# The value products moved ahead of the transposed scores, in every step of a gated cross-attention kernel

### Which function is being tuned?

```python
# B, S, DM = 4, 256, 256; H, K, DC, DQ, R = 16, 128, 64, 192, 64
xn    = layernorm(x)
q_hk  = (xn @ Wq.T).reshape(b, s, H, K)
q_big = einsum('bshk,hkq->bshq', q_hk, w_kc_q)
kv_rope = kv_c * cos[None] + rotate_half(kv_c) * sin[None]
q_r   = einsum('bshq,hqr->bhsr', q_big, W_qr)
k_r   = einsum('bld,hdr->bhlr', kv_rope, W_kr)
attn  = softmax(einsum('bhsr,bhlr->bhsl', q_r, k_r), axis=-1)
ctx_c = einsum('bhsl,bld->bhsd', attn, kv_rope)
out   = einsum('bhsd,hkd->bshk', ctx_c, w_kc_kv).reshape(b, s, H * K) @ Wo.T
x = x + tanh(g_xattn[0]) * out
x = x + tanh(g_ffn[0]) * (layernorm(x) @ (weight * scale_weight[:, None]).T + bias)
```

### Which lines change?

The products of values(p, b - 2), or of values(p - 1, b + 2) in a pair's first two steps, are put ahead of scores_t(p, b); they stood at the end of the step. The wait for the values themselves (once, in step 2) moves with them. The program of no other engine changes.

```diff
@@ -902,6 +902,12 @@
                     if isinstance(p, int) and p == NP - 1 and b == B - 1:
                         pe.wait_ge(nlo_set, NP)
                         turn_context(0, 4, NP)
+                    if isinstance(p, int) and p == 0 and b == 2:
+                        pe.wait_ge(v_set, 1)
+                    if b >= 2:
+                        values(p, b - 2)
+                    elif not isinstance(p, int) or p > 0:
+                        values(p - 1, b + 2)
                     if not (isinstance(p, int) and p == 0 and b == 1):
                         scores_t(p, b)
                     if opening:
@@ -923,12 +929,6 @@
                     elif b == 1 or b > 1 and is_at_most(p, NP - 3):
                         wait(pe, max_set, 2 * (4 * p + b + 2) + 1)
                         (None, fold_n, fold_1, fold_2)[b](p if b == 1 else p + 2)
-                    if isinstance(p, int) and p == 0 and b == 2:
-                        pe.wait_ge(v_set, 1)
-                    if b >= 2:
-                        values(p, b - 2)
-                    elif not isinstance(p, int) or p > 0:
-                        values(p - 1, b + 2)
                     if isinstance(p, int) and p == NP - 1 and b == B - 2:
                         pe.wait_ge(mxt_set, STEPS)
                         turn_context(0, 0, 4)
```

### What did one profiled run look like?

How to read it: one execution, slowest core, us unless ns; L and a number is a source line. 1 busy time by engine, 2 the same in 40 slices (tenths; PEclk the granted TensorE clock), 3 DMA queues, 4 the chain that set the end, 5 groups by cost and what they waited for, 6 DMA issues and landing times.

```text
span 184.3 us, 4628 instructions
## 1 busy us (share of the span) xinstructions
PE 170.6 (93%) x1768; PEld 148.1 (80%) x1768; DVE 135.4 (73%) x313; ACT 125.6 (68%) x241; POOL 79.0 (43%) x50
## 2 busy tenths in 40 slices
PE   0999987999999999999999999999999999999993
PEld 0677855977987888797798788878777999999992
DVE  4766978759777876976987687697874487777863
ACT  3359887887887889788788788978879633333410
POOL 0052004664456554466545656447649411111220
PEclk9999999999999999999999999999999999999998
DMA  5994323432552344243154231223100000000003
GB/s 170 362 278 137 99 63 79 115 92 49 126 145 51 100 111 114 52 138 93 43 134 119 81 100 42 48 41 93 44 17 4 0 0 28 32 28 30 4 0 114
DMA packets 10134, 15.56 MB, mean 84 GB/s; under 512 B 1537, under 2 KB 4865, under 8 KB 10113
## 3 DMA queue, kind: packets, MB, share of 16 engines
q1 hardware_dynamic: 10112, 15.28, 30.2%
HBM read 9.96 MB, written 1.05 MB: 60 GB/s over the span
## 4 chain that ended last, share of the span: by engine, by line
PE 66%; DVE 14%; ACT 8%; DMA 6%; issue 3%; SPq 0%; DVEq 0%; ACTq 0%
PE ps_a L712 16%; PE ps_t L712 15%; PE ps_s L712 15%; PE ps_c L712 14%; DVE mx L551 6%; DMA f1w<-w_f_dram 6%; DVE q_hl L544 5%; PE ps_s L789 3%; ACT q_hl L351 2%; DVE m_lo L498 2%; ACT m_hi L340 1%; PE ps_t L815 1%; PE ps_s L815 1%; ACT p_hi L408 1%; PE ps_t L956 1%
## 5 line engine op out<-in xcount | busy, mean ns | idle before, releaser
L316 POOL TENSOR_TENSOR p_lo<-p_f,p_hi 128x1024 f16<-128x1024 f32 x32 | 68.4, 2141 | 54.1 <-ACT p_hi L408 47.1
L551 DVE TENSOR_REDUCE mx<-ps_s 128x2 f32<-128x512 f32 x64 | 43.5, 690 | 8.7 <-PE ps_s L712 6.7
L393 ACT ACTIVATE p_f<-ps_t 128x1024 f32<-128x1024 f32 x32 | 32.7, 1023 | 8.8 <-PE ps_t L712 8.7
L408 ACT ACTIVATE p_hi<-ps_t 128x1024 f16<-128x1024 f32 x32 | 32.7, 1022 | 0.0
L544 DVE TENSOR_TENSOR q_hl<-ps_a,q_hl 64x256 fp32r<-64x256 f32 x64 | 27.1, 423 | 3.3 <-ACT q_hl L351 1.9
L712 PEld LDWEIGHTS ps_c<-v_hi,p_hi 128*128 128x128 f16 x256 | 23.6, 98 | 6.4 <-issue 3.6
L712 PE MATMUL ps_s<-k_hi,q_hl 128*128 128x256 f32 x128 | 26.9, 294 | 1.4 <-DVE m_lo L498 0.3
L351 ACT ACTIVATE q_hl<-ps_a 64x256 fp32r<-64x256 f32 x64 | 24.1, 376 | 5.9 <-PE ps_a L712 5.5
L712 PE MATMUL ps_c<-v_hi,p_hi 128*128 128x65 f16 x256 | 27.0, 196 | 0.2 <-DVE cx L561 0.2
L712 PE MATMUL ps_c<-v_lo,p_hi 128*128 128x64 f16 x256 | 26.7, 193 | 0.0
L712 PE MATMUL ps_c<-v_hi,p_lo 128*128 128x65 f16 x256 | 26.7, 193 | 0.0
(11 more groups left out here) (111 smaller groups left out, 361.6 us busy)
## 6 DMA issues: line engine op xcount, KB each, us to landing
q_hm<-q_hl SPq DMA_DIRECT2D x32, 128.0 KB, 2.3
wo<-w_o_dram SPq DMA_DIRECT2D x8, 320.0 KB, 3.0
f1w<-w_f_dram SPq DMA_DIRECT2D x8, 288.0 KB, 3.0
wq<-w_q_dram SPq DMA_DIRECT2D x8, 256.0 KB, 3.3
out_dram<-y SPq DMA_DIRECT2D x8, 128.0 KB, 1.7
kvr<-kv_rope_dram SPq DMA_DIRECT2D x1, 640.0 KB, 5.2
x_sb<-x_rows_dram SPq DMA_DIRECT2D x2, 256.0 KB, 3.5
wkr<-w_kr_dram SPq DMA_DIRECT2D x8, 64.0 KB, 2.0
```

The lines of the kernel that those rows point to most:

```text
L316: nc.gpsimd.tensor_tensor(p_lo[:, b].rearrange("p j h s -> p (j h s)"), p_f32[:, b % 2, :], p_hi[:, b].rearrange("p j h s -> p (j h s)"), ...
L393: nc.scalar.activation(p_f32[:, b % 2, :], scores_t, ACT.Exp)
L408: nc.scalar.activation(p_hi[:, b].rearrange("p j h s -> p (j h s)"), scores_t, ACT.Exp).then_inc(phi_set, 1)
L551: nc.vector.tensor_reduce(mx[:, b, 2 * h:2 * h + 2], ps_s[:, h, :].rearrange("p (c l) -> p c l", c=SC), AX_X, ALU.max).then_inc(max_set, 1)
```

### How long did it take before?

| what | before |
|---|---|
| time, median of 3 | 186.79 us |
| profiled execution: its own time, its span | 186.31 us, 184.3 us |
| PE busy | 170.6 us (93%) |
| VectorE (DVE) busy | 135.4 us (73%) |
| ScalarE (ACT) busy | 125.6 us (68%) |
| GpSimd (POOL) busy | 79.0 us (43%) |
| mean granted TensorE clock | 0.996 |
| chain that ended last | PE 66%, DVE 14%, ACT 8%, DMA 6% |

### Faster or slower?

Slower: a run takes 8.2% more time than it did.

The changed kernel takes 201.88 us (median of 4 runs, 201.24 to 203.4), against 187.03 us for the kernel before (median of 4 runs, 186.3 to 191.79). The ratio, 1.082 with a 95% interval from 1.0729 to 1.0911, compares fast runs alone and leaves out the slow one of 191.79 us. It is 15 us slower, where 5 were forecast, and the time lies outside the range. The profiled execution took 201.31 us with a span of 199.5 us, at a mean granted clock of 0.997 (0.996 before), so the clock has no part in it.

The account below looks back on a forecast made before the run. TensorE was taken as all but never idle, the other engines closely behind. Seven pairs at 0.8 us (5.6 us) plus 0.4 us for the last, on 186.8 us, gave 192.8, lowered to 192.0 us for overlapping waits; range 188.0 to 196.0.

Parts of the forecast that it names:

- 0.4 us at the end: Last pair: transposed scores come later and no products cover the wait for their exponentials, some 0.4 us added.
- The step that failed: Sum of a pair's losses: later exponentials in step b = 0 and values waiting for contexts, 0.8 us per pair.
- waits for the context before: Around the fold of n: values come early while VectorE writes the context before them last, another 0.4 us per pair.
- ScalarE's path: Step b = 0: exponentials 0.75 us later delay copies of queries and folded matrix, then the maxima, about 0.4 us per pair.
- The rival: VectorE's waits for value products vanish, ScalarE's pauses never reach the maxima, TensorE loses only waits: 185.3 us; chance of faster 0.07.

### Why the prediction fell short: the cover of one maximum, and two paths close together

The forecast was slower, 192.0 us, from 0.8 us in each of seven pairs and 0.4 us at the end. The direction was right; the changed kernel took 201.88 us, out of the range of 188 to 196, and the loss was about three times the one forecast.

**The main cause, stated outright.** The value products (0.75 us of TensorE) used to run between the h = 0 scores (one head of a pair, made to take their maxima) and the turn of the maxima (their transposition on TensorE), beside the VectorE maximum of those scores. From scores to turn the loop takes 1.18 to 1.19 us by itself (in step b = 1 after the change, 99.20 to 100.39), and TensorE had 1.66 to 1.82 us of work there before. Moved ahead of the transposed scores, the same 0.75 us lie in the chain, and in the gap only the fold is left. Per middle pair (a pair of heads makes four steps, b = 0 to 3) that is 0.75 + 1.19 - 1.66 = 0.28 us in step b = 1, 0.11 us in b = 2 and 0.27 us in b = 3, 0.66 us together, the largest single part of the 1.74 us by which a middle pair grew (15.43 to 17.17 us). It was shown apart by putting the value products after the transposed scores but still ahead of the h = 0 scores: the exponentials were as early as before, and the kernel still took 194.23 us against 186.66, half of the loss. With that maximum shortened by 0.27 us, steps b = 1 and b = 3 of the changed kernel gained 0.27 and 0.33 us, where in the kernel before neither gained anything.

**The step that failed** is the list of what a pair loses. It had two terms, later exponentials that reach the maxima in step b = 0, and waits for the context before. The forecast followed the delay of the transposed scores to ScalarE, let the maxima matter in step b = 0 alone, and put what the value products had been covering where they stood at nothing, without a reason. In the trace before, the maximum (92.03 us) starts beside them (92.06) and the turn (92.81) stands right behind them. The 0.66 us per pair were absent from the sum.

**ScalarE's path** (later exponentials make the copy of the folded matrix m later, and so the maxima of step b = 0) was told as a mechanism and mis-sized: 0.4 us per pair expected in step b = 0, 0.19 us measured in the changed kernel, where m's low half starts 2.45 us after the turn and not 2.26. Part of even that does not come from late exponentials: with the value products between the transposed scores and the h = 0 scores, where the exponentials are as early as before and the folds come later in the step, m's low half was already 0.12 us late. But the path is not harmless. With the h = 0 scores put ahead of the transposed scores, the maxima were covered again and step b = 1 fell from 3.58 to 3.30 us, and yet the kernel took 204.51 us, since the exponentials came later still and the low halves of the folds with them. The two paths stand within some tenths of a microsecond of each other; relieving one shows the other.

**Waits for the context before** were expected at 0.4 us per pair and came out at 0.53: 0.20 us in step b = 1 and 0.33 us in b = 2, read as the time from the h = 1 scores to the transposed scores beyond the 0.75 us of the products and the 0.32 and 0.23 us that this way took before. Taking the context earlier in step b = 1 alone took 0.26 us a pair away, and the kernel went to 199.35 us (from 201.88).

**The remaining 0.36 us per pair** were not forecast: the first transposed-score product behind the value products held the next one off by 0.31 us, where it was 0.23 us behind score products (0.08 us in each of three steps, 0.25 us per pair), and the way from a turn to the h = 1 scores is 0.11 us longer over steps b = 2 and b = 3. 0.66 + 0.19 + 0.53 + 0.36 = 1.74 us, the measured difference of a pair.

**The first and the last pair** were given 0.4 us for the end and nothing for the opening. With the new order in the six inner pairs alone the kernel took 197.25 us, so these two, with what follows them, have 201.88 - 197.25 = 4.6 us. In the trace TensorE waits 0.68 us ahead of 33.16 us, where the first value products need the low half of the exponentials from GpSimd, and 1.19 us once in the last pair, where they wait for a context that stands behind the low half of n on VectorE. The first of these waits is not the same in every execution: with the context taken earlier in step b = 1, an edit that touches nothing ahead of this place, GpSimd began its first low half at 29.59 us instead of 30.88 and the wait was absent. How the rest divides was not tried.

**The rival**, that waits of VectorE for value products would vanish and TensorE lose only waits (185.3 us), had a true first half: those waits of 4.9 us fell to 0.4 us. That bought nothing, since VectorE then waited for scores instead (18.6 us for 6.7).

What stays open is how the loss divides when both paths are relieved at once; no run did that.

### What carries over to other kernels?

When a block of work is moved on the engine that bounds, price the place that it leaves as well as the place that it enters: list what the other engines do during the block, and for the next wait behind it compare the loop's own length (here 1.19 us from scores to turn) with the work that is left to cover it. Work that nothing waits for belongs in exactly that gap. The Trainium skill puts the method in "Perfetto Trace Analysis", Optimization Strategy: find the gaps on the engine in question and ask which instruction updates the semaphore that ends each. Before a move the gap has to be worked out for the order that the change will make, since it stands in no trace yet. And where several paths lie within tenths of a microsecond of each other, a step's loss should be summed over every wait in it, with a wide range: here five terms of 0.11 to 0.66 us a pair (cover, context, ScalarE's path, first product behind the value products, way to the h = 1 scores) made 1.74.

### What was not expected of the hardware?

A 128x512 product of the transposed scores that follows the 16-bit value products lasted 0.48 us and its follower started 0.32 us after it (98.18 to 98.50), where one that follows other score products lasted 0.39 to 0.40 us and its follower started 0.23 to 0.24 us later (93.88 to 94.12 in the kernel before). In the kernel before the same 0.31 us appear in step b = 0, where the product follows the fold with wkr (101.49 to 101.80), whose operands the program does not write as float32r as it does those of the score products. That a change of operand type costs some 0.08 us is the reading of these places, and was not tested alone.
